# A new head, and another way to spread the affine rows, in a fusion layer on one core

**Trace summary.** The page is one execution under the profiler, slowest core; times in us unless marked ns, Lnnn a source line. Parts: engine busy times, 40 slices in busy tenths (PEclk is TensorE's granted clock), DMA queues, the critical chain, the costliest instruction groups (busy, mean ns, idle before and its releaser), DMA issues.

```text
span 143.8 us, 2262 instructions
## 1 busy us (share of the span) xinstructions
PE 130.4 (91%) x842; PEld 116.0 (81%) x842; DVE 111.1 (77%) x252; ACT 69.6 (48%) x100; POOL 53.2 (37%) x68
## 2 busy tenths in 40 slices
PE   7969299869999989998999999999999399999992
PEld 7746199547888869997999888888799289999991
DVE  0059986798989878998779999799784598997721
ACT  3003537977558596564022175778766063642000
POOL 1006800981571212330020220000399999894000
PEclk9999959999999999999999999999999999999999
DMA  4899960000000000000000078878300111102222
GB/s 130 297 410 387 419 254 8 0 0 2 0 0 0 0 5 0 0 0 0 5 0 0 0 27 27 29 28 26 17 5 0 36 37 39 41 0 73 73 78 73
DMA packets 4875, 9.08 MB, mean 63 GB/s; under 512 B 640, under 2 KB 3200, under 8 KB 4608
## 3 DMA queue, kind: packets, MB, share of 16 engines
q1 hardware_dynamic: 4864, 8.93, 26.9%
HBM read 6.83 MB, written 1.57 MB: 58 GB/s over the span
## 4 chain that ended last, share of the span: by engine, by line
PE 40%; DMA 18%; DVE 14%; POOL 13%; issue 7%; SPq 4%; ACT 3%; POOLq 0%; DVEq 0%
PE psum L422 25%; DMA spread_parts<-row_parts 12%; DMA h<-text_in 6%; PE psum L488 5%; PE psum L428 5%; DVE bn_stats L933 4%; POOL h L836 3%; PE psum L453 3%; SPq L404 2%; POOL embed_lo L859 2%; POOL bn_rstd L817 2%; DVE xn L914 2%; POOL norm_rstd L812 2%; ACT act_qkv L690 1%; DVE norm_stats L902 1%
## 5 line engine op out<-in xcount | busy, mean ns | idle before, releaser
L422 PE MATMUL psum<-down_sign,gT_hi 128*128 128x256 f32 x96 | 23.6, 286 | 0.0
L422 PE MATMUL psum<-down_sign,gT_lo 128*128 128x256 f32 x96 | 23.3, 282 | 0.0
L812 POOL TENSOR_TENSOR norm_rstd<-norm_var,minus_half 128x4 f32<-128x4 f32 x6 | 6.7, 1111 | 38.2 <-DVE norm_var L908 38.2
L723 ACT ACTIVATE gT_hi<-psum,columns 128x512 fp32r<-128x512 f32 x24 | 15.2, 688 | 10.5 <-PE psum L428 10.5
L517 PE MATMUL psum<-up_sign,x2T_hi 128*128 128x512 f32 x48 | 19.4, 405 | 0.0
L1020 DVE SCALAR_TENSOR_TENSOR gT_lo<-psum,columns,gT_hi 128x512 fp32r<-128x512 f32 x24 | 16.8, 742 | 2.7 <-ACT gT_hi L723 2.7
L518 PE MATMUL psum<-up_sign,x2T_low 128*128 128x512 f32 x48 | 18.8, 392 | 0.0
L422 PEld LDWEIGHTS psum<-down_sign,gT_lo 128*128 128x128 f32 x96 | 18.4, 191 | 0.1
L422 PEld LDWEIGHTS psum<-down_sign,gT_hi 128*128 128x128 f32 x96 | 18.3, 191 | 0.1
L690 ACT ACTIVATE act_qkv<-psum,bn_shift,bn_slope 128x512 f32<-128x512 f32 x18 | 12.7, 775 | 9.1 <-DVE bn_shift L967 9.1
L718 ACT ACTIVATE g<-psum 128x1024 f32<-128x1024 f32 x12 | 12.3, 1027 | 9.6 <-PE psum L518 8.3
(11 more groups left out here) (97 smaller groups left out, 284.6 us busy)
## 6 DMA issues: line engine op xcount, KB each, us to landing
embed<-embed_in SPq DMA_DIRECT2D x6, 384.0 KB, 7.8
out<-h SPq DMA_DIRECT2D x12, 128.0 KB, 1.7
h<-text_in SPq DMA_DIRECT2D x2, 512.0 KB, 7.4
w_up<-w_up_in SPq DMA_DIRECT2D x1, 1024.0 KB, 10.6
w_down<-w_down_in SPq DMA_DIRECT2D x1, 1024.0 KB, 12.3
w_qkv<-w_qkv_in SPq DMA_DIRECT2D x1, 512.0 KB, 9.8
spread_parts<-row_parts SPq DMA_DIRECT2D x4, 128.0 KB, 13.7
w_qkv<-w_qkv_in SPq DMA_DIRECT2D x1, 256.0 KB, 9.3
```

Of the source, the lines that this page charges most:

```text
L422: last = pe.matmul(dst, stationary, moving, start=(i == 0), stop=(i == len(pairs) - 1))
L723: act.activation(gT_hi[s % 2][:, c, :], full(("gT", c, order[s])), ACT.Copy, scale=ln_w[:, c:c + 1])\
```

**Starting point.**

| | before |
|---|---|
| time, median of 2 runs | 144.76 us (144.65 to 144.88) |
| the profiled execution: its own time | 145.6 us |
| its span | 143.8 us |
| TensorE busy | 130.4 us (91%) |
| VectorE busy | 111.1 us (77%) |
| ScalarE busy | 69.6 us (48%) |
| GpSimd busy | 53.2 us (37%) |
| DMA q1, share of 16 engines | 26.9% |

**Task.**

```python
patches = inputs.reshape(b, h // p, p, w // p, p, c)            # 8 images of 128x128x3, p = 16
patches = jnp.transpose(patches, (0, 1, 3, 2, 4, 5)).reshape(b, -1, p * p * c)
h = jnp.einsum('bnf,fh->bnh', patches, W)                       # 64 tokens of 256 for each image
h = jnp.concatenate([h, txt], axis=1)                           # + 128 text tokens: 8 x 192 = 1536
h = h + attn(_layernorm(h), Wq, gq, bq, Wk, gk, bk, Wv, gv, bv, Wp, bp)
h = h + ffn(_layernorm(h), W_fc, ln_w, ln_b, W_proj)

def _branch(x, W, gamma, beta):                                 # in attn, for q, k and v
    hf = jnp.einsum('bnd,ed->bne', x, W).reshape(B * N, D)
    mean, var = jnp.mean(hf, axis=0), jnp.var(hf, axis=0)       # over all 1536 tokens
    hn = (hf - mean) * jax.lax.rsqrt(var + BN_EPS) * gamma + beta
    return jax.nn.sigmoid(4.0 * (hn - V_TH))
# attn: qk = heads(q * k) * scale; vv = v_h^T v_h; out = qk vv; out Wp^T + bp

# ffn: weights rounded to -1, 0, 1 by their mean absolute value
h = gelu(jnp.einsum('btd,hd->bth', x, absmean(W_fc)))
h = layernorm(h, ln_w, ln_b)                                    # over 1024
return jnp.einsum('bth,dh->btd', h, absmean(W_proj))
```

**Change tried.** Embedding chunks 4 and 5 are no longer split into high and low parts but multiplied in fp32 as the other four; the text transposes stand between the chunks. The layer normalisation's statistics of the image tiles are read from PSUM. ScalarE, TensorE and VectorE take several pieces of the head in another order, the projection's bias is loaded last and added to `h` once all tiles are normalised, and the embedding chunks and the text come from contiguous arrays. The two rows are spread to all partitions by a product with ones, from two signed copies of the four row parts, and copied out of PSUM by ScalarE; the four DMAs and GpSimd's sum are gone.

```diff
--- before.py
+++ after.py
@@ -41,8 +41,7 @@
 V, K, Q = 0, 1, 2
 
 GROUP_ORDER = (1, 2, 0)
-WARM_UP_PRODUCTS = 6
-EMBED_SPLIT = (4, 5)
+WARM_UP_PRODUCTS = 7
 
 STATISTICS_AFTER = (((3,), (4,), (), (5,)), ((6, 7), (8,), (9,), (10,)), ((11,), (), (), ()))
 
@@ -67,8 +66,8 @@
             use(("xnT", k, group), 4 + 2 * n + k)
 
     use(("qkv", V, 0, first), 4)
-    use(("qkv", V, 0, second), 5)
-    use(("qkv", V, 1, first), 6)
+    use(("qkv", V, 1, first), 5)
+    use(("qkv", V, 0, second), 6)
     for k in range(DIM_CHUNKS):
         use(("xnT", k, image), k)
     use(("qkv", V, 1, second), 7)
@@ -77,8 +76,10 @@
     use(("qkv", K, 0, first), 2)
     use(("qkv", K, 0, second), 3)
     use(("qkv", K, 0, image), 4)
+    use(("qkv", K, 1, first), 0)
     use(("absmean",), 5)
-    use_groups("qkv", (K, 1), (0, 6, 7))
+    use(("qkv", K, 1, second), 6)
+    use(("qkv", K, 1, image), 7)
     use(("valueT", 0, first), 1)
     use(("valueT", 0, second), 5)
     use(("qkv", Q, 0, first), 2)
@@ -127,6 +128,7 @@
     proj(image, 1, 7)
     use(("ffn_rows",), 3)
     up(first, 0)
+    use(("rows",), 5)
     up(first, 1)
     x2T(second, (6, 7))
     up(first, 2)
...
@@ -214,13 +214,12 @@
         up_abs, _, after = place("up_abs", [P, DIM_CHUNKS * HIDDEN], fp32, at_x2T)
         down_abs, _, _ = place("down_abs", [P, HIDDEN_CHUNKS * DIM], fp32, after)
         squares, _, _ = place("squares", [P, 2 * P])
-        columns, _, _ = place("columns", [P, 31])
+        columns, _, _ = place("columns", [P, 32])
         proj_bias, _, _ = place("proj_bias", [P, DIM])
         ones, _, _ = place("ones", [P, P])
         minus_half, _, _ = place("minus_half", [P, GROUP_TILES])
 
-        row_parts, _, _ = place("row_parts", [4, DIM])
-        spread_parts, _, _ = place("spread_parts", [P, 4, DIM])
+        row_parts, _, _ = place("row_parts", [4, 2, DIM])
         rows, _, _ = place("rows", [P, 2, DIM])
         row_weights, _, _ = place("row_weights", [P, HIDDEN_CHUNKS, 4], fp32r)
         norm_stats, _, _ = place("norm_stats", [P, 2, TILES, 6])
@@ -249,7 +248,7 @@
         shift = columns[:, 6:12]
         hidden_affine = columns[:, 12:28].rearrange("p (c r) -> p c r", r=2)
         ln_w = columns[:, 12:28:2]
-        row_sign = columns[0:4, 30:31]
+        row_sign = (columns[0:4, 30:31], columns[0:4, 31:32])
         half_mask = (columns[:, 28:29], columns[:, 29:30])
         bn_gain, _, _ = place("bn_gain", [P, 6])
         bn_minus_gain, _, _ = place("bn_minus_gain", [P, 6])
...
@@ -349,7 +347,9 @@
                 c, half = at
                 return gram_ready, 2 * c + half + 1
             if kind == "ffn_rows":
-                return row_parts_ready, 1
+                return row_parts_ready, 2
+            if kind == "rows":
+                return rows_ready, 1
             if kind == "mix":
                 c, group = at
                 return att_lo_ready, DIM_CHUNKS * order.index(group) + c + 1
@@ -374,11 +374,10 @@
         @blk.sync
         def _(sp):
             def load_embed(f):
-                sp.dma_start(embed[:, f, :], embed_in[:, f, :]).then_inc(embed_loaded[f], 16)
+                sp.dma_start(embed[:, f, :], embed_in[f]).then_inc(embed_loaded[f], 16)
 
             def load_text(n):
-                tiles = slice(GROUP_TILES * n, GROUP_TILES * (n + 1))
-                sp.dma_start(h[:, GROUP_TILES * (n + 1):GROUP_TILES * (n + 2), :], text_in[:, tiles, :])\
+                sp.dma_start(h[:, GROUP_TILES * (n + 1):GROUP_TILES * (n + 2), :], text_in[n])\
                     .then_inc(text_loaded[n], 16)
 
             load_embed(0)
@@ -387,21 +386,16 @@
             load_embed(2)
             load_text(1)
             load_embed(3)
+            sp.dma_start(squares[:, :], squares_in).then_inc(identity_loaded, 16)
             load_embed(4)
-            sp.dma_start(squares[:, :], squares_in).then_inc(identity_loaded, 16)
             load_embed(5)
             sp.dma_start(w_qkv[:, :, 0:DIM], w_qkv_in[:, :, 0:DIM]).then_inc(w_v_loaded, 16)
             sp.dma_start(w_qkv[:, :, DIM:3 * DIM], w_qkv_in[:, :, DIM:3 * DIM]).then_inc(w_kq_loaded, 16)
             sp.dma_start(columns[:, :], columns_in).then_inc(constants_loaded, 16)
-            sp.dma_start(proj_bias[:, :], proj_bias_in.partition_broadcast(P)).then_inc(constants_loaded, 16)
             sp.dma_start(w_up[:, :], w_up_in).then_inc(w_up_loaded, 16)
             sp.dma_start(w_down[:, :], w_down_in).then_inc(w_down_loaded, 16)
             sp.dma_start(w_proj[:, :, :], w_proj_in).then_inc(w_proj_loaded, 16)
-
-            sp.wait_ge(row_parts_ready, 1)
-            for r in range(4):
-                row = row_parts[r:r + 1, :].rearrange("r (a d) -> r a d", a=1).broadcast_to([1, P, DIM])
-                sp.dma_start(spread_parts[:, r, :], row).then_inc(rows_spread, 16)
+            sp.dma_start(proj_bias[:, :], proj_bias_in.partition_broadcast(P)).then_inc(proj_bias_loaded, 16)
 
             for n, t in enumerate(final_order):
                 sp.wait_ge(final_ready, n + 1)
@@ -540,38 +534,33 @@
                 pe.matmul(psum[:, 7, 0:P], ones[:, :], ones[:, :], start=True, stop=True)
 
 
-            for f in range(PATCH_CHUNKS):
-                if f == PATCH_CHUNKS - 2:
-                    pe.wait_ge(identity_loaded, 16)
-                    for n in range(2):
-                        for k in range(DIM_CHUNKS):
-                            transpose_xn("xnT", k, order[n])
-                if f in EMBED_SPLIT:
-                    part = EMBED_SPLIT.index(f)
-                    pe.wait_ge(embed_lo_ready, part + 1)
-                    hi, lo = embed_hi[:, part, :], embed_lo[:, part, :]
-                    operands = [(hi, hi), (hi, lo), (lo, hi)]
-                else:
-                    pe.wait_ge(embed_loaded[f], 16)
-                    operands = [(embed[:, f, :], embed[:, f, :])]
+            def embed_chunk(f):
+                pe.wait_ge(embed_loaded[f], 16)
                 for t in range(IMAGE_TILES):
-                    for n, (patches, weights) in enumerate(operands):
-                        last = pe.matmul(psum[:, BANK[("embed", t)], 0:DIM], patches[:, P * t:P * (t + 1)],
-                                         weights[:, GROUP:GROUP + DIM], start=(f == 0 and n == 0),
-                                         stop=(f == PATCH_CHUNKS - 1 and n == len(operands) - 1))
+                    last = pe.matmul(psum[:, BANK[("embed", t)], 0:DIM], embed[:, f, P * t:P * (t + 1)],
+                                     embed[:, f, GROUP:GROUP + DIM], start=(f == 0), stop=(f == PATCH_CHUNKS - 1))
                     if f == PATCH_CHUNKS - 1:
                         last.then_inc(bank_full[BANK[("embed", t)]], 1)
 
+            def xnT_group(group):
+                for k in range(DIM_CHUNKS):
+                    transpose_xn("xnT", k, group)
+
             first, second, image = order
+            for f in range(4):
+                embed_chunk(f)
+            pe.wait_ge(identity_loaded, 16)
+            xnT_group(first)
+            embed_chunk(4)
+            embed_chunk(5)
+            xnT_group(second)
             pe.wait_ge(w_qkv_lo_ready, 1)
             pe.wait_ge(xT_lo_ready, 2)
             qkv(V, 0, first)
+            qkv(V, 1, first)
             pe.wait_ge(xT_lo_ready, 4)
             qkv(V, 0, second)
-            qkv(V, 1, first)
-
-            for k in range(DIM_CHUNKS):
-                transpose_xn("xnT", k, image)
+            xnT_group(image)
             qkv(V, 1, second)
             qkv(V, 0, image, lows_ready=DIM_CHUNKS * 2)
             qkv(V, 1, image)
@@ -579,13 +568,14 @@
             qkv(K, 0, first)
             qkv(K, 0, second)
             qkv(K, 0, image)
+            qkv(K, 1, first)
 
             bank = claim(("absmean",))
             pe.wait_ge(abs_ready, 2)
             pe.matmul(bank[:, 0:2], ones[:, :], abs_sums[:, :], start=True, stop=True)\
                 .then_inc(bank_full[BANK[("absmean",)]], 1)
-            for group in order:
-                qkv(K, 1, group)
+            qkv(K, 1, second)
+            qkv(K, 1, image)
 
             value_transpose(0, first)
             value_transpose(0, second)
@@ -643,6 +633,10 @@
 
             pe.wait_ge(up_ready, 2)
             up_tile(0, 0)
+            bank = claim(("rows",))
+            pe.wait_ge(row_parts_ready, 2)
+            pe.matmul(bank, ones[0:4, :], row_parts[:, :, :].rearrange("r a d -> r (a d)"), start=True, stop=True)\
+                .then_inc(bank_full[BANK[("rows",)]], 1)
             up_tile(0, 1)
             x2T_group(1)
             up_tile(0, 2)
@@ -726,39 +720,33 @@
             first, second, image = order
             act.preload_act_table(ACT.Sigmoid)
 
-            def split_embed(part):
-                act.wait_ge(embed_loaded[EMBED_SPLIT[part]], 16)
-                act.activation(embed_hi[:, part, :], embed[:, EMBED_SPLIT[part], :], ACT.Copy)\
-                    .then_inc(embed_hi_ready, 1)
-
```

(110 more changed lines are left out.)

**Effect.**

| | before | after |
|---|---|---|
| time, median | 145.6 us (142.95 to 147.5, 10 runs) | 139.15 us (138.38 to 140.02, 11 runs) |
| the profiled execution: its own time | 145.6 us | 140.02 us |
| its span | 143.8 us | 138.2 us |
| granted clock, mean of the profiled span | 0.988 | 1.00 |
| TensorE busy | 130.4 us (91%) | 131.0 us (95%) |

Disturbed executions of the kernel before are left out of the ratio but not of the median, which is why the ratio is nearer to 1 than the quotient of the two medians.

The account below looks back on a forecast made before the run. The prediction took TensorE to set the pace, standing still twice, in the head and late behind the rows; 4.0 us for the head (cut from 5.2) and 1.4 us for the rows made 5.4 us, giving 139.4 us, range 137.2 to 142.2.

Parts of the forecast that it names:

- The collision, read from one stretch and its shortest member: Head: the eight text normalisations' 5.66 us, above eight times the shortest, was put down to GpSimd computing the low halves.
- TensorE's idle time in the head, 2.5 us and 2.1 us: Head: 2.5 us of TensorE idle time before 19 us filled, and 2.1 us later filled by earlier image tiles.
- The cut from 5.2 to 4.0 us: Head: the summed gain of 5.2 us was counted as 4.0 because ScalarE is busy 9.73 of 10.8 us there.
- strongest way to slower: Bias adds between GpSimd's powers and ScalarE's extra, regrouped work delay sigmoids, spending the head's gain: 145.5 us; over 2% slower, 0.04.
- The rows, 2.2 us less 0.8 us of product: Late rows: the product gives back TensorE's 2.2 us wait and costs two passes of 0.4 us, a 1.4 us gain.
- The 0.8 us for two chunks in fp32: Head: a loss of about 0.8 us, an fp32 chunk costing 1.99 us against twelve faster products.
- The low clock in the head, 1.4 us: Head, split products of chunks 4 and 5: 1.4 us of low clock mostly avoided (0.33 of 4.2 us).

**Why the prediction was right, and where its steps were off.**

The prediction was 139.4 us, with a range of 137.2 to 142.2 and 0.82 for faster; 139.15 us were measured. It summed 4.0 us for the head and 1.4 us for the rows, 5.4 us from the 144.76 us it started from, and 5.6 us were measured from there. The head's gain and the part of it that is lost again were both taken too small, by 2.1 and by 1.5 us, and made up for each other: that the total came so near is in part luck.

The main cause of the gain is that TensorE is no longer kept waiting in the head, above all by VectorE's collision with GpSimd. The eight text normalisations took 5.66 us while GpSimd computed the low halves of two embedding chunks and 2.83 us without it, and TensorE stood still for 1.06 and 1.48 us, waiting for normalised tiles. With these splits into high and low halves alone taken out of the kernel before, it ran 2.0 us faster, compared at a full granted clock (141.2 us, the mean of two, against 143.2 us); with the splits alone put back into the kernel after, it ran 2.2 us slower (141.39 us), where 1.3 us of TensorE's waits were for the low halves themselves. The second cause is the rows: spreading them by the product with ones instead of the four DMAs, alone, made the kernel before 1.4 us faster at full clock, and the DMAs put back made the kernel after 2.7 us slower (141.84 us). The third is the clock: executions of the kernel before at a mean clock of 0.988 took 1.5 us more than those at 1.00, and the kernel after was at 0.999 or 1.00 in every one.

- **The collision, read from one stretch and its shortest member: right.** The shortest normalisation in the trace took 0.40 us, the longest 1.89; after the change all twelve took 0.40 to 0.41. The Trainium skill, on the page SBUF — State Buffer, section "Who interferes with whom", says that VectorE and GpSimd share a pair of ports as an exclusive lock and that an operation in a two-port mode then blocks, or is blocked, for the whole length of the other. The trace agrees: the longest normalisation took 1.89 us, about the 1.8 us of one of GpSimd's two subtractions (3.62 us together).
- **TensorE's idle time in the head, 2.5 us and 2.1 us from the busy columns: the size was off.** The stretch from the first text transposes to the first v product on the image tokens got 7.3 us shorter, where 5.2 us were summed for it. A product that stands alone shows a record of 0.33 to 0.5 us, and in a stream the next one starts after 0.11 to 0.23 us, so a trickle of single products counts as busy. The same 16 transposes spread over 5.53 us before and were "busy" for 2.99; packed they take 1.8 (the next product starts 1.00 us and 0.79 us after the first of each group of eight). The slack was 3.7 us, not 2.5.
- **The cut from 5.2 to 4.0 us because ScalarE was busy 9.73 of 10.8 us: too small, and wrong in its cause.** Counted from the first text transposes, 4.6 of the 7.3 us were left at the value transposes, so 2.7 us were lost where 1.2 were cut; and ScalarE was not the limit. With GpSimd's additions of the bias left out, TensorE never waited from 30.00 to 47.32 us although ScalarE was busy for 15.25 of these 17.32 us. The additions, moved between the batch norm's powers, hold up VectorE's operations on one column (0.69 instead of 0.16 us for a slope, 0.59 instead of 0.22 for a shift). With the additions left out the kernel took 136.31 us; with eight of the twelve moved forward to 21.7 us it took 137.53 us. The late bias is a part of the change that costs 1.6 us. The prediction had this place in its strongest way to slower, as a matter of GpSimd's own order and ScalarE's; but GpSimd sat idle for 1.06 us or more before each next power, and the runs showed the collision on VectorE instead.
- **The rows, 2.2 us less 0.8 us of product: right as a mechanism.** The product took 1.05 us, not 0.8: an embedding chunk's eight passes take 1.99 us, 0.25 us each, and twice the columns is 0.5 us for each of two passes, where the prediction put 0.4. The part is right in size at full clock (1.4 us alone). Its worth in the new kernel was 2.7 us instead of 1.4: with the DMAs back, TensorE's wait of 2.2 us was followed by a granted clock of 0.50 for some 3 us in the profiled execution, and all four executions had a mean clock of 0.987 to 0.988.
- **The 0.8 us for two chunks in fp32: right.** They take 3.62 us after; the 24 faster products start 0.12 us apart at full clock, which makes 2.9 us, so 0.7 us more.
- **The low clock in the head, 1.4 us: right.** In the trace before, the clock was at 0.50, the 1.2 GHz level, from 19.02 to about 21.6 us (0.68 in the mean from 19.02 to 23.21 us), after TensorE had been busy 2.99 of 5.53 us; in the trace after it never fell. 0.32 of 4.19 us is 1.3 us, and the executions of the kernel before at 1.00 and at 0.988 differ by 1.5 us. The Trainium skill, on the page TensorE: Matmul & The Clock Gate, section "Terms", puts the price at the time spent low times one minus its share of full speed. The trace agrees: 2.6 us at 0.50 make 1.3 us. Which part of the change does it was not told apart: in the traces the low clock in the head is absent both with the splits alone taken out of the kernel before and with the splits alone put back into the kernel after.

At full clock the sum closes: 143.2 - 139.15 = 4.1 us, of which the splits are 2.2, the rows 1.4, and all the rest 0.5, in which the late bias is -1.6 and so the order of the products, the statistics from PSUM and the early image tiles together some +2.1. This takes the parts as additive, but the traces bear it out: from the first text transposes to the same value transpose it is 34.3 us in the kernel before without the splits, 33.5 us in the kernel after, and 31.9 us with the eight additions early, so the new head without its late bias is worth 2.5 us over the old one without splits. The pieces of that, the contiguous arrays and the seventh warm-up product among them, were not parted from each other by a run.

**What to carry to other kernels.**

Before costing TensorE's idle time, compare what a stretch holds with how long the same products take in a stream; the busy column hides the gaps between single products. Work put on GpSimd is not free where VectorE runs short operations on the critical path: look at the shortest and the longest of one group, and place GpSimd's work beside VectorE's reads of PSUM, which it did not stretch here (1.88 and 1.89 us). A wait of TensorE can cost more than its length, as the 2.2 us here, worth 2.7 us even after paying 1.05 us for the product that removed it; so look at the clock of the runs too. Undo each part of a change by itself: here one of them cost 1.6 us inside a gain of 3.5%. And compare traces from a common point of the program: the first text transposes alone began anywhere from 12.23 to 13.78 us in kernels with the same head.

**What the runs showed of the hardware that was not expected.**

- The same wait of 2.2 us was followed by full clock in the profiled execution of the kernel before (1.00 from 114.4 us on, with its low stretch in the head), but by half clock in that of the kernel after with the rows' DMAs put back, and in that of the kernel before with the splits taken out. Of this last one, three windows show it: the wait and the two stretches behind it (busy us of TensorE, its weight loads, VectorE, ScalarE and GpSimd; then the granted clock):

```profile
107.60:109.90 2.30, 0.07 (x1) 0.00 (x0) 1.19 (x3) 0.00 (x0) 2.04 (x4) 1.00 0.00 0
109.90:111.30 1.40, 1.39 (x8) 1.16 (x9) 1.40 (x3) 0.69 (x1) 1.30 (x2) 0.74 0.28 94
111.30:112.70 1.40, 1.40 (x5) 1.17 (x4) 1.37 (x4) 0.69 (x1) 1.22 (x3) 0.50 0.00 0
```

  The clock fell to the 1.2 GHz level when TensorE was at work again. What decides whether such a wait is followed by a low clock was not tried.
- An addition of 0.7 us on GpSimd stretched an operation of VectorE on 128x1 elements by 0.53 us and one on 128x512 elements with both inputs in SBUF (the low half of the projection's weight) from 0.68 to 1.23 us, and left the batch norm's statistics from PSUM alone.
- The mean granted clock sorts the times of one kernel. Fourteen executions of the kernel before took 143.0 to 143.85 us at 1.00, 144.3 to 145.3 us at 0.988, 146.1 and 146.2 us at 0.976 and 147.2 to 147.6 us at 0.965, without an overlap. At 1.00 the four executions with the splits put back lie within 0.3 us (141.21 to 141.53), but those of the kernel after, at 0.999 and 1.00, within 1.6 us, so the clock is not all.
